# Masks and roots moved between steps of a graph layer, and its bias entered by three bfloat16 products

## What was changed

- ScalarE: `make_mask(n + 3)` runs in step n after the copies of the first rows; before, `make_mask(n + 2)` stood at the step's head. The roots of graph n-2 stand at the head of step n; before, those of n-1 stood at its end, ahead of `copy_keys`.
- VectorE: the mask is made a step ahead in the same way; index and head fold stand ahead of `make_perm`; the two merges are apart, with the fold of tiles 1 and 2 between them, and both layer norms follow; the inversion of graph n-2 comes a step later.
- SyncE: the loads of x transposed, of the adjacency four graphs ahead and of x are put in another order.
- TensorE: the bias enters each bank by three bfloat16 products instead of one float32 product; VectorE splits it once.

```diff
--- before.py
+++ after.py
@@ -190,7 +190,8 @@
         count = sb("count", [P, N], F16)
         power = sb("power", [P, BITS], I32)
         ones = sb("ones", [P, P], BF16)
-        ones_row = sb("ones_row", [1, P], F32)
+        bias_rest = sb("bias_rest", [1, 4 * C], F32)
+        bias_low = sb("bias_low", [1, 4 * C], BF16)
         eps = sb("eps", [P, 1], F32)
         w_self = sb("w_self", [P, C], F32)
         w_agg = sb("w_agg", [P, C], F32)
@@ -268,6 +269,7 @@
         s_count = sem("count_made")
         s_weights = sem("weights_loaded")
         s_ready = sem("constants_made")
+        s_bias = sem("bias_split")
         s_raw = [sem(f"raw_loaded_{q}") for q in range(4)]
         s_mask = [sem(f"mask_made_{q}") for q in range(4)]
         s_sign = sem("signs_made")
@@ -335,33 +337,37 @@
 
         @block.sync
         def _(sp):
-            def load_adj(n):
-                for q in range(4):
+            def load_adj(n, quarters=(2, 3, 0, 1)):
+                for q in quarters:
 
                     wait(sp, s_mask[q], n)
                     sp.dma_start(raw[:, 2 * q:2 * q + 2, :],
                                  adj_t[bass.ds(n, 1), 2 * q * P:(2 * q + 2) * P, :]
                                  .rearrange("a (j p) i -> p (a j) i", p=P)).then_inc(s_raw[q], 16)
 
-            def load_x(n):
+            def load_xt(n):
                 wait(sp, s_self, 2 * n)
                 sp.dma_start(xt_in[:, :], x_t[bass.ds(n, 1), :, :].rearrange("a c i -> c (a i)")).then_inc(s_xt, 16)
+
+            def load_x(n):
                 wait(sp, s_z, 2 * n)
                 sp.dma_start(x_in[:, :, :], x[bass.ds(n, 1), :, :].rearrange("a (t p) c -> p (a t) c", p=P)).then_inc(s_x, 16)
 
-            load_adj(0)
-            load_adj(1)
+            load_adj(0, range(4))
+            load_adj(1, range(4))
             sp.dma_start(z[:, :, :].rearrange("p t c -> p (t c)"), x_first).then_inc(s_first_x, 16)
             sp.dma_start(w_self[:, :], w[0:C, :]).then_inc(s_weights, 16)
             sp.dma_start(w_agg[:, :], w[C:2 * C, :]).then_inc(s_weights, 16)
             sp.dma_start(bias_row[:, :], bias).then_inc(s_weights, 16)
-            load_adj(2)
+            load_adj(2, range(4))
+            load_xt(0)
             load_x(0)
             load_adj(3)
-            with sp.Fori(1, B - 3) as n:
-                load_adj(n + 3)
-                load_x(n)
-            for n in range(B - 3, B):
+            load_adj(4)
+            for n in range(1, B):
+                load_xt(n)
+                if n + 4 < B:
+                    load_adj(n + 4)
                 load_x(n)
             sp.wait_ge(s_y_last, 1)
             sp.dma_start(out[B - 1:B, HN:N, :].rearrange("a (t p) c -> p (a t) c", p=P), z[:, 4:8, :]).then_inc(s_out[1], 16)
@@ -535,7 +541,8 @@
                 wait(pe, s_z, 2 * n + h - 1)
                 if h == 1:
                     pe.wait_ge(s_bits, 3 * (newest + 1))
-                nc.tensor.matmul(out_ps[h][:, :], ones_row[:, :], bias_row[:, :], start=True, stop=False)
+                for k, row in enumerate((upper(bias_row[:, :]), upper(bias_rest[:, :]), bias_low[:, :])):
+                    nc.tensor.matmul(out_ps[h][:, :], ones[0:1, :], row, start=(k == 0), stop=False)
                 for t, dst in out_tiles(h):
                     last = nc.tensor.matmul(dst, xt_in[:, t * P:(t + 1) * P], w_self[:, :], start=False, stop=False)
                 last.then_inc(s_self, 1)
@@ -590,6 +597,7 @@
             sort_keys(1)
             step(0, 0, first=True)
             pe.wait_ge(s_weights, 48)
+            pe.wait_ge(s_bias, 1)
             step(1, 1)
             for n in range(2, B - 2):
                 step(n, n % 2)
@@ -688,24 +696,22 @@
 
             def step(n, side, first=False, late=False):
 
-                if n >= 2 and not late:
-                    make_mask(n + 2)
+                if n >= 2:
+                    for h in range(2):
+                        root(n - 2, h)
                 if not late:
                     make_nearest(n + 2)
                     copy_bits(n + 2)
                 if not first:
                     copy_first_rows(n - 1)
+                if n + 3 < B:
+                    make_mask(n + 3)
                 if n >= 2:
                     for h in range(2):
                         normalise(n - 2, h)
                 if not late:
                     transpose_perm(n, side, range(T))
                     copy_ranks(n + 2, side)
-                if not first:
-                    for h in range(2):
-                        root(n - 1, h)
-                if first:
-                    make_mask(3)
                 if not late:
                     copy_keys(n + 2)
 
@@ -730,6 +736,8 @@
                 step(n, n % 2)
             step(B - 2, 0, late=True)
             step(B - 1, 1, late=True)
+            for h in range(2):
+                root(B - 2, h)
             copy_first_rows(B - 1)
             for h in range(2):
                 normalise(B - 2, h)
@@ -768,7 +776,6 @@
                               (power, "power")):
                 setup(v.tensor_copy(dst[:, :], const_of(name)))
             setup(v.memset(ones[:, :], 1.0))
-            setup(v.memset(ones_row[:, :], 1.0))
             setup(v.memset(eps[:, :], EPS))
             v.wait_ge(s_count, 1)
             setup(v.tensor_copy(count[:, :], agg_t[:, :].bitcast(I32)))
@@ -911,6 +918,13 @@
                 step(v.tensor_tensor(first_x[:, 2, :], left, upper(left), ALU.subtract))
                 step.settle()
                 v.sem_inc(s_split, 1)
+
+            def split_bias(step):
+
+                v.wait_ge(s_weights, 48)
+                step(v.tensor_tensor(bias_rest[:, :], bias_row[:, :], upper(bias_row[:, :]), ALU.subtract))
+                step.settle()
+                v.tensor_tensor(bias_low[:, :], bias_rest[:, :], upper(bias_rest[:, :]), ALU.subtract).then_inc(s_bias, 1)
 
             def make_perm(step, n):
 
@@ -1163,19 +1177,18 @@
                     v.scalar_tensor_tensor(out=shift[:, 4 * h:4 * h + 4], in0=mean_var[:, 4 * h:4 * h + 4, 0], scalar=-1.0,
                                            in1=inv_std[:, 4 * h:4 * h + 4], op0=ALU.mult, op1=ALU.mult).then_inc(s_inv, 1)
 
-            def merge_first_rows(n):
-
-                for h in range(2):
-                    v.wait_ge(s_turned, 2 * n + h + 1)
-                    v.wait_ge(s_picked_row, 2 * n + h + 1)
-                    half = agg_t[:, h * HN:(h + 1) * HN]
-                    v.tensor_tensor(half, aggt_ps[h][:, :], half, ALU.max).then_inc(s_aggt, 1)
+            def merge_first_rows(n, h):
+
+                v.wait_ge(s_turned, 2 * n + h + 1)
+                v.wait_ge(s_picked_row, 2 * n + h + 1)
+                half = agg_t[:, h * HN:(h + 1) * HN]
+                v.tensor_tensor(half, aggt_ps[h][:, :], half, ALU.max).then_inc(s_aggt, 1)
 
             def step_of(step, n, side, late=False, last=False):
 
                 first = n == 0
-                if not late:
-                    make_mask(n + 2)
+                if first:
+                    make_mask(2)
                 if not first:
                     reduce_tiles(step, n - 1, 1 - side, LATE)
                     finish_agg(step, n - 1, 1 - side)
@@ -1203,29 +1216,30 @@
                     split_first_x(step)
                 if not first:
                     split_low(step, rested)
+                    if n >= 2:
+                        invert(step, n - 2, range(2))
                     if not last:
                         expand(step, 0, NG)
+                        load_flag(n + 1, 1 - side)
+                        make_index(step, n + 1, 1 - side)
+                    reduce_head(step, n, side)
                 if not late:
                     make_perm(step, n + 2)
-                if not first:
-                    if not last:
-                        load_flag(n + 1, 1 - side)
-                        make_index(step, n + 1, 1 - side)
-                    merge_first_rows(n - 1)
-                    reduce_head(step, n, side)
+                if n + 3 < B:
+                    make_mask(n + 3)
                 if late:
                     transpose_perm(n, side)
                 if not first:
-                    layer_norm(step, n - 1, 0)
+                    merge_first_rows(n - 1, 0)
                 reduce_tiles(step, n, side, EARLY[0])
+                free_rows(step, EARLY[0])
                 if not first:
-                    layer_norm(step, n - 1, 1)
-                free_rows(step, EARLY[0])
+                    merge_first_rows(n - 1, 1)
+                    for h in range(2):
+                        layer_norm(step, n - 1, h)
                 if not last:
                     reduce_tiles(step, n, side, EARLY[1])
                     free_rows(step, EARLY[1])
-                if not first:
-                    invert(step, n - 1, range(2))
 
             step = Steps()
             make_mask(0)
@@ -1236,18 +1250,22 @@
```

(6 more changed lines are left out.)

## The program it belongs to

```python
def reference(x, adj, W, b):                 # x: 8 x 1024 x 128, adj: 8 x 1024 x 1024, B N C = 8 1024 128, S = 25
    mask = adj != 0
    scores = where(mask, -arange(N), -inf)
    vals, idx = top_k(scores, S)             # the first 25 neighbours of each node
    feats = where(valid, x[idx], -inf)
    agg = feats.max(axis=2)
    agg = where(degree <= S, maximum(agg, 0), agg)
    out = relu(concat([x, agg]) @ W + b)
    return layernorm(x + out)
```

## Where the time went without the edit

| | before |
|---|---|
| time, median of 3 runs | 406.6 us (405.68 to 406.96) |
| profiled execution, its own time | 406.35 us |
| span of the profiled execution | 404.1 us |
| mean granted TensorE clock | 0.785 |
| TensorE busy | 296.2 us (73%) |
| VectorE busy | 298.3 us (74%) |
| ScalarE busy | 236.5 us (59%) |
| GpSimd busy | 258.1 us (64%), 240 gathers of 1067 ns |
| chain that ended last | TensorE 46%, VectorE 30%, ScalarE 11%, issue 9%, DMA 3% |

### Profiler output for the unedited kernel

One profiled execution on the slowest core, in us unless ns is written; L12 is line 12 of the kernel. 1 busy time (PEld: TensorE's weight loads), 2 busy tenths in 40 slices (PEclk: granted clock), 3 DMA queues, 4 the chain that ended last, 5 costly groups with the idle time before them and its releaser, 6 DMA issues.

```text
span 404.1 us, 7455 instructions
## 1 busy us (share of the span) xinstructions
PE 296.2 (73%) x2616; PEld 193.8 (48%) x2616; DVE 298.3 (74%) x1013; ACT 236.5 (59%) x296; POOL 258.1 (64%) x256
## 2 busy tenths in 40 slices
PE   0576580699963999469972999459996984693991
PEld 0365380486562558326572467436483442351541
DVE  3496998989898567974898657974898759529815
ACT  1497289989919895488919796388925000400402
POOL 1007877878777774777647772777737778778400
PEclk9997596598995589856995579955996796598596
DMA  7998485169328941498108941324214511721401
GB/s 302 410 402 305 120 314 196 45 199 293 118 58 296 285 130 35 107 339 272 53 28 277 295 145 27 97 48 141 62 28 117 139 52 40 208 54 39 131 14 52
DMA packets 34922, 63.38 MB, mean 157 GB/s; under 512 B 4929, under 2 KB 21569, under 8 KB 34882
## 3 DMA queue, kind: packets, MB, share of 16 engines
q1 hardware_dynamic: 19138, 42.87, 29.3%
q0 software_dynamic: 7680, 15.74, 16.3%
q10 hardware_dynamic: 8064, 4.27, 3.5%
HBM read 58.66 MB, written 4.19 MB: 156 GB/s over the span
## 4 chain that ended last, share of the span: by engine, by line
PE 46%; DVE 30%; ACT 11%; issue 9%; DMA 3%; SPq 0%; DVEq 0%; ACTq 0%
PE bank L524 22%; PE bank L540 7%; PE bank L538 7%; ACT mask L650 6%; DVE agg L779 5%; PE bank L452 4%; DVE stats L1151 3%; DMA raw<-in_adj_t 3%; DVE z L1146 2%; ACT keys L638 2%; ACT nearest L621 2%; DVE perm_t L1036 2%; PE bank L467 1%; DVE mean_var L1154 1%; DVE tops L948 1%
## 5 line engine op out<-in xcount | busy, mean ns | idle before, releaser
L373 POOL DMA_INDIRECT rows<-in_table,index x240 | 256.1, 1067 | 121.2 <-issue 86.5
L676 ACT ACTIVATE std<-mean_var,eps 128x4 f32<-128x4 f32 x16 | 4.8, 298 | 122.1 <-DVE mean_var L1154 122.1
L497 PE MATMUL bank<-bits,perm 128*128 128x128 bf16 x512 | 58.2, 219 | 2.6 <-DVE perm L928 2.5
L498 PE MATMUL bank<-high,perm 128*128 128x128 bf16 x512 | 58.2, 219 | 0.0
L661 ACT ACTIVATE distance<-rank_row,cst 128x1024 f16<-128x1024 f16 x48 | 54.5, 1136 | 2.4 <-ACT z L682 2.4
L524 PE MATMUL bank<-perm_t,agg 128*128 128x512 bf16 x128 | 50.7, 396 | 3.1 <-DVE lowest L1138 3.1
L497 PEld LDWEIGHTS bank<-bits,perm 128*128 128x128 bf16 x512 | 50.1, 98 | 4.5 <-issue 2.6
L665 ACT ACTIVATE perm_t<-distance 128x1024 bf16<-128x1024 f16 x48 | 50.7, 1057 | 1.5
L524 PE MATMUL bank<-perm_t,rest 128*128 128x512 bf16 x128 | 50.7, 396 | 0.0
L498 PEld LDWEIGHTS bank<-high,perm 128*128 128x128 bf16 x512 | 50.1, 98 | 0.1
L524 PE MATMUL bank<-perm_t,lowest 128*128 128x512 bf16 x128 | 50.0, 391 | 0.0
(11 more groups left out here) (126 smaller groups left out, 512.7 us busy)
## 6 DMA issues: line engine op xcount, KB each, us to landing
raw<-in_adj_t SPq DMA_DIRECT2D x32, 1024.0 KB, 12.0
xt_in<-in_x_t SPq DMA_DIRECT2D x8, 512.0 KB
x_in<-in_x SPq DMA_DIRECT2D x8, 512.0 KB, 4.1
rows<-in_table,index POOLq DMA_INDIRECT x240, 2.8
out<-z ACTq DMA_DIRECT2D x15, 256.0 KB, 4.3
z<-in_x_first SPq DMA_DIRECT2D x1, 512.0 KB, 11.2
cst<-in_const ACTq DMA_DIRECT2D x1, 324.5 KB, 5.0
out<-z SPq DMA_DIRECT2D x1, 256.0 KB, 2.8
```

The source lines that it names most:

```text
L373: pool.indirect_dma_start(dst, None, table, bass.IndirectOffsetOnAxis(ap=idx, axis=0)).then_inc(done, 16)
L497: nc.tensor.matmul(dst, weights, bits[:, t, :, 0:GB], start=(t == 0), stop=False)
L498: last = nc.tensor.matmul(dst, weights, high[:, t, :], start=False, stop=(t == T - 1))
```

## A guess before measuring

The prediction took a ring of engines closing in 40 to 41 us, then GpSimd's gathers at 41.0 us a step, as the bound; about 4.2 us off each of five steps, 21 in all, gave 386 us, range 378 to 400.

## Measured

The kernel now needs 3.2% less time.

The changed kernel took 393.7 us (median of 4, 389.69 to 395.52) against 406.14 us before (median of 4, 404.98 to 406.96). The ratio is 0.9682, with a 95% interval of 0.9603 to 0.9761. Ratios and intervals here leave out slow executions, of which there was one: 392.04 us, of the changed kernel with its two merges together. The profiled execution took 395.52 us (the slowest of the four), with a span of 393.3 us against 404.1.

What follows compares the result with a forecast made beforehand.

Steps and rivals of the forecast that it cites:

- the ring: Middle step: TensorE, VectorE and ScalarE wait for each other; without mask and root it closes in 40 to 41 us, before 46.4.
- the early fold: VectorE's head fold ahead of the permutation: said to remove GpSimd's 21.9 us of waits for it, 4.4 a step.
- the danger: Strongest way to end slower: later merge idles TensorE before sorting, clock halves, some 7 us take 14; 411 us, slower 0.05.
- GpSimd becomes the floor: Middle steps: once the ring closes in 40 to 41 us, GpSimd's gathers set the step at 41.0 us.
- the bias saves 1.4 us a step: TensorE's bias products: 4.0 us a step at the low clock fall to an estimated 2.6 with six passes.
- 30 gathers take 41.0 us: GpSimd in each step: 30 gathers at 1.07 us, plus 0.30 of issue ahead of each.
- start and tail stay: Start and end of the kernel, outside the five shortened steps: claimed to keep their length.
- the second merge comes later: VectorE: the second half's merge stands behind perm, two mask quarters and tiles 1 and 2, about 2.7 us later.

## Review

### Why the forecast time held and one of its reasons did not

The kernel became 12.4 us faster (406.1 to 393.7 us). The main cause is that the masks and roots, with the loads reordered to feed them, left the ring in which TensorE, VectorE and ScalarE wait for each other in turn. GpSimd's gathers had come late with that ring. With these moves, but index, merges, head fold and bias as before, the kernel took 390.5 us, and GpSimd's waits for free rows, 21.9 us before, were gone. (The layer norms had moved too, behind the fold of tiles 1 and 2. Masks, roots, loads and norms were not tried one by one.) From there the gathers follow each other with gaps of 0.3 us and are the floor. The moves are enough for the gain; that they are necessary for it is not shown, since the early fold as the only change came to 394.8 us by another way, and fold and bias without the moves were not run. The forecast was 386 us in a range of 378 to 400, so the time lies inside it, with a gain of 12.4 us where 20 were forecast.

- **That the ring set the step and that the change shortens it to 40 to 41 us: right.** The middle step fell from 46.4 to 41.0 us. The 46.4 us were one of the longer steps: by the starts of the gathers, the five steps from graph 2 to 7 averaged 44.7 us before and 41.5 after, 3.2 less a step where 4.2 were forecast. The chain of the changed kernel still goes through a ring of VectorE and TensorE, which closes in 41.0 us; it is 53% VectorE, 20% TensorE and only 9% gathers.
- **That the danger was idle time of TensorE ahead of sorting: it came elsewhere.** Sorting ran at the full clock (8.0 us from 202 to 210, granted clock 1.00). But TensorE idled for 7.2 us ahead of the turn of agg, waiting for VectorE's rank, and the turn then ran at a granted clock of 0.71, where it had 1.00 before.
- **That GpSimd becomes the floor and its 21.9 us of waits vanish: right, with little to spare.** In the changed kernel each of the 239 gaps between gathers is about 0.3 us, and idle time between gathers fell by 20.4 us. The ring of 41.0 us is almost as long as a step's gathers.
- **That the early fold is what removes those waits: wrong.** This is the step of the forecast that failed as a reason. Put back behind both merges, with masks and roots still moved, the fold held up no gather, and the kernel took 387.4 us, less than the changed kernel. With the early index and fold as the only change GpSimd still waited 11.7 us for free rows, so they remove about half. That kernel took 394.8 us, near the time of the whole change, because its tail was shorter as well (20.8 us from the last gather to the end, 24.1 before). The fold came late because the whole ring was late. The wait names the last event ahead of the gather, and a shorter ring brings that event forward as well.
- **That the bias saves 1.4 us a step: right in kind.** It was 1.2 us (1.39 a half in place of 2.00, at the low clock). Alone it brought the kernel to 398.4 us, since before the change it lay in the ring. What it adds to the other moves is not resolved by these runs.
- **That 30 gathers take 41.0 us: mis-sized.** The term took the mean gather of before, 1067 ns. It measured 1087, 4.8 us over the kernel. Most of that comes with the mask standing right behind the permutation on VectorE: three gathers of 3.15 us start near the end of the permutation and end 0.12 us after the mask, and a fourth, of 3.05 us, starts as the mask does. With the mask moved behind the layer norms there was no such gather, their busy time was 256.7 us, and the kernel took 389.0. The Trainium skill, page "SBUF — State Buffer", section "SBUF: two separate sides", says that VectorE in a mode that uses two ports and GpSimd lock each other out of a shared port pair for whole instructions. The gather that ends 0.12 us after the mask agrees with that, but no run here shows which port it is.
- **That start and tail stay: wrong by 3.5 us for the tail.** From the last gather to the end it took 27.65 us in place of 24.1. Two things meet there. In the last step the second merge stands behind the fold of rows that are still being gathered, 4.4 us after the first merge, so TensorE comes late to graph 7's work and begins the last turn 6.4 us after the last gather. And that work ran at a granted clock of 0.51, 10.5 us for what took 6.3 us at 0.90 in the kernel with the mask moved, whose merge was as late and whose tail was 23.3 us. With both merges ahead of that fold, at a clock of 0.61, the tail was 22.8 us and the kernel took 389.7. What set the clock in each of these executions is open.

The last two terms, 4.8 and 3.5 us, are about the 8 us between the forecast gain and the measured one. The forecast did see that the second merge comes later, but weighed it only in the middle steps, where taking it away left the pace of the gathers as it was. The new wait of TensorE for the rank (40.4 us in five waits) wasn't seen ahead either. It arises because VectorE does index and head fold before it makes the rank, and it is gone with them put back. It cost the turn its clock; what it cost in time alone is not measured.

### What to carry to other kernels

When an engine waits for an event inside a ring of engines, moving that event forward and shortening the ring can both remove the wait; try each alone, since the second may make the first superfluous, as here, where the kernel was faster without the first. Two single changes can reach nearly the same time by different ways, so read where each won it before calling one the cause. Once a change has put one engine back to back, its instructions' own lengths are the time: look at what runs beside them. And check an order that is harmless in the middle steps once more in the last step, where what it waits for comes at the very end, and look at the clock there too.

### What the runs showed of the hardware

A gather of GpSimd that takes 0.94 us by itself took 3.15 us when it began just before VectorE's permutation (f16 to bf16, 128x1024) passed into the mask (int32 to bf16, 128x2048, two of them). It ended 0.12 us after the last of them. When the same two mask instructions ran apart from the permutation, the two gathers beside them took 1.72 and 1.53 us. The first of these ended at 248.37 us, 0.12 us after the first mask instruction (247.06 us, 1.19 long), though the second had followed at once (248.17 us). So how long a gather is held depends on when it starts among VectorE's instructions, and two that follow each other at once did not always hold it through both.

The same products of TensorE ahead of the last turn took 10.5 us at a granted clock of 0.51 and 6.3 us at 0.90.
